# First head group of an attention layer: who rounds the weights, who takes the rests, zero products in the waits of TensorE, and transposes ordered by tile

### Which function is being tuned?

```python
q = (x @ Wq).reshape(B, T, HQ, DH).transpose(0, 2, 1, 3)      # B 4, T 512, D 256
kv = (x @ Wkv).reshape(B, T, 2, HK, DH)
k = kv[:, :, 0].transpose(0, 2, 1, 3)
v = kv[:, :, 1].transpose(0, 2, 1, 3)
k = jnp.repeat(k, g, axis=1)                                   # g = 4
v = jnp.repeat(v, g, axis=1)
q = q * cos + _rotate_half(q) * sin
k = k * cos + _rotate_half(k) * sin
scores = jnp.einsum('bhqd,bhkd->bhqk', q, k) * scale
scores = jnp.where(causal, -jnp.inf, scores)
attn = jax.nn.softmax(scores.astype(jnp.float32), axis=-1).astype(x.dtype)
out = jnp.einsum('bhqk,bhkd->bhqd', attn, v)
out = out.transpose(0, 2, 1, 3).reshape(B, T, HQ * DH)
return out @ Wo
...
x = _layernorm(x + _L0_attn_ref(x, L0_attn_Wq, L0_attn_Wkv, L0_attn_Wo), axis=-1)
```

### Which lines change?

In group 0 ScalarE instead of VectorE rounds the weights, VectorE instead of GpSimd takes their rest, and ScalarE instead of VectorE copies the values. The weights of group 1 are rounded between the value copies of tiles 1 and 2. Zero products (128 x 128 by 128 x 512) are put in four places: 16 ahead of the wait for the rounded input, 8 ahead of the wait for the rounded weights, 6 behind the projection, 5 behind the transposes. Keys and queries are turned as each tile is ready, and no longer bank by bank after the last tile; a wait for all four value copies stands ahead of the first transpose. VectorE's wait for the constants moves behind its first rests of keys and queries.

```diff
--- before.py
+++ after.py
@@ -403,7 +403,10 @@
                         return mm
 
 
+                    pe.wait_ge(zeros_ready, 1)
+                    keep_clock(pe, s_bank[0], 16)
                     pe.wait_ge(x_rounded, 1)
+                    keep_clock(pe, s_bank[0], 8)
                     pe.wait_ge(w_rounded, 1)
                     for t in range(TT + 1):
                         if t < TT:
@@ -414,8 +417,15 @@
                         if t:
                             project_terms(0, t - 1, TERMS[1:]).then_inc(projected, 1)
                     pe.wait_ge(consts_in, 16 * CONSTS)
-                    for n in range(3):
-                        turn_qk(0, n)
+                    keep_clock(pe, s_bank[0], 6)
+                    pe.wait_ge(v_read, TT)
+                    for t in range(TT):
+                        pe.wait_ge(qk_ready, t + 1)
+                        for n, at in enumerate((HEADS, 0, 2)):
+                            mm = pe.transpose(qk_bank[n][:, t * P:(t + 1) * P], qk[:, t, at:at + 2, :].rearrange("p h r -> p (h r)"), ident[:])
+                            if t == TT - 1:
+                                mm.then_inc(qk_turned[n], 1)
+                    keep_clock(pe, s_bank[0], 5)
                     for c in (2, 0, 1):
                         score(0, 0, c)
                     for i in range(G0):
@@ -526,9 +536,18 @@
 
                     act.wait_ge(x_in, 16)
                     act.copy(x_t[0][:], x_raw).then_inc(x_rounded, 1)
+                    round_weights(0)
+
+                    def take_first_values(t):
+                        act.wait_ge(rotated, t + 1)
+                        act.copy(v_next[:, t, :], project_bank(0, t)[:, QK_COLS:COLS]).then_inc(v_read, 1)
+
+                    for t in range(TT):
+                        take_first_values(t)
+                        if t == 1:
+                            round_weights(1)
                     for n in range(3):
                         round_qk(0, n)
-                    round_weights(1)
                     exp(0, 0, 2)
                     for i in range(G0):
                         exp(i, 0, 0)
@@ -586,7 +605,8 @@
                         dve.tensor_tensor(by_cos, src, cos, ALU.mult)
                         dve.tensor_tensor(by_sin[:, :, 0:hd], src[:, :, hd:DH], sin_lo, ALU.mult)
                         dve.tensor_tensor(by_sin[:, :, hd:DH], src[:, :, 0:hd], sin_hi, ALU.mult).then_inc(rotated, 1)
-                        dve.tensor_copy(v_next[:, t, :], project_bank(i, t)[:, QK_COLS:COLS]).then_inc(v_read, 1)
+                        if i:
+                            dve.tensor_copy(v_next[:, t, :], project_bank(i, t)[:, QK_COLS:COLS]).then_inc(v_read, 1)
 
                     def maxima(i, h, c):
                         dve.wait_ge(scored[c], i * HEADS + h + 1)
@@ -630,16 +650,16 @@
                     dve.memset(half[:], -0.5)
                     dve.memset(mask_rows[:, 0:T - P], 0.0)
 
-                    dve.wait_ge(w_in[0], 16)
-                    dve.tensor_copy(w_qkv[0][:, 0], w_raw[:, 0]).then_inc(w_rounded, 1)
                     dve.wait_ge(x_rounded, 1)
                     dve.tensor_tensor(x_t[1][:], x_raw, x_t[0][:].bitcast(F32), ALU.subtract).then_inc(x_t_ready, 1)
-                    dve.wait_ge(consts_in, 16 * CONSTS)
+                    dve.wait_ge(w_rounded, 1)
+                    dve.tensor_tensor(w_qkv[1][:, 0], w_raw[:, 0], w_qkv[0][:, 0].bitcast(F32), ALU.subtract).then_inc(w_split, 1)
                     dve.wait_ge(rope_in, 16)
                     for t in range(TT):
                         take_qk(0, t)
                     for n in range(2):
                         rest_qk(0, n)
+                    dve.wait_ge(consts_in, 16 * CONSTS)
                     maxima(0, 0, 2)
                     maxima(0, 0, 0)
                     for i in range(G0):
@@ -760,7 +780,6 @@
                             pool.sem_inc(dp_mixed_ready, 1)
 
                     prepare = [(scale_down, 0), (scale_down, 1)] + [(butterfly, s, w) for s in range(3) for w in range(2)]
-                    rest_weights(0)
                     for t in range(TT):
                         add_rotated(0, t)
                     rest_weights(1)
```

### What does the profiler show before the change?

One profiled execution on the slowest core, in us unless ns is written; L12 is line 12 of the kernel. 1 busy time (PEld: TensorE's weight loads), 2 busy tenths in 40 slices (PEclk: granted clock), 3 DMA queues, 4 the chain that ended last, 5 costly groups with the idle time before them and its releaser, 6 DMA issues. The chain is left out here.

```text
span 353.3 us, 6892 instructions; the slowest of 8 cores (349.6 to 353.3 us)
## 1 busy us (share of the span) xinstructions
PE 328.4 (93%) x2226; PEld 273.7 (77%) x2226; DVE 235.3 (67%) x734; ACT 209.7 (59%) x548; POOL 164.7 (47%) x210
## 2 busy tenths in 40 slices
PE   1679999999999999999999999899999899998993
PEld 1669879698787978879697877777898776768993
DVE  2466889888897988989854024274356777743985
ACT  2075888969788897878965200374514788812430
POOL 2534345177576586656120101028855797410431
PEclk9957999999999999999999999999999999999999
DMA  7109901111000000100000000400353114000000
GB/s 222 60 3 321 275 2 45 32 46 32 0 8 26 2 32 0 33 0 2 31 3 0 3 0 0 150 1 0 121 170 94 51 61 121 0 2 0 4 2 30
DMA packets 6515, 17.51 MB, mean 50 GB/s; under 512 B 1488, under 2 KB 2128, under 8 KB 6096
## 3 DMA queue, kind: packets, MB, share of 16 engines
q1 hardware_dynamic: 6480, 17.07, 15.8%
HBM read 16.81 MB, written 0.26 MB: 48 GB/s over the span
## 5 line engine op out<-in xcount | busy, mean ns | idle before, releaser
L513 ACT ACTIVATE a_probs<-bank,a_nmax 128x256 f32<-128x256 f32 (+3 forms) x128 | 66.8, 530 | 11.8 <-DVE a_nmax L596 9.5
L596 DVE CUSTOM_DVE_ANT_0 bank<-bank,mask_rows 128x256 f32<-128x256 f32 (+3 forms) x128 | 60.9, 508 | 11.9 <-PE bank L352 11.6
L352 PE MATMUL bank<-a_k_t,a_q_t 128*128 128x256 f32 (+2 forms) x256 | 63.6, 358 | 1.1 <-DVE a_q_t L626 0.6
L521 ACT COPY a_probs_t<-bank 128x512 f32<-128x512 f32 x64 | 36.6, 589 | 26.0 <-PE bank L368 25.7
L317 PE MATMUL bank<-a_w_qkv,x_t 128*128 128x384 f32 x192 | 43.1, 365 | 8.9 <-DVE a_w_qkv L634 7.2
L368 PE MATMUL bank<-ident,a_probs 128*128 128x128 f32 x320 | 50.0, 276 | 0.0
L317 PEld LDWEIGHTS bank<-a_w_qkv,x_t 128*128 128x128 f32 x192 | 35.6, 205 | 10.6 <-issue 8.0
L352 PEld LDWEIGHTS bank<-a_k_t,a_q_t 128*128 128x128 f32 x256 | 40.4, 198 | 4.1 <-issue 2.1
L713 POOL TENSOR_TENSOR a_qk<-a_q_cos,a_q_sin 128x320 f32<-128x320 f32 x32 | 27.9, 872 | 32.6 <-DVE a_q_sin L588 32.3
L368 PEld LDWEIGHTS bank<-ident,a_probs 128*128 128x128 f32 x320 | 39.2, 142 | 4.9 <-ACT a_probs L513 1.3
L388 PE MATMUL bank<-a_probs_t,a_v 128*64 128x512 f32 (+3 forms) x256 | 38.0, 439 | 0.8 <-ACT a_spread L525 0.7
(11 more groups left out here) (162 smaller groups left out, 635.6 us busy)
## 6 DMA issues: line engine op xcount, KB each, us to landing
a_w_raw<-in_w_qkv SPq DMA_DIRECT2D x8, 384.0 KB, 4.2
w_raw<-in_w_experts SPq DMA_DIRECT2D x5, 512.0 KB, 3.6
a_ug_raw<-in_w_ug SPq DMA_DIRECT2D x8, 256.0 KB, 2.8
a_w_out<-in_w_o SPq DMA_DIRECT2D x1, 2048.0 KB, 13.4
raw_room<-in_w_experts SPq DMA_DIRECT2D x4, 512.0 KB, 5.7
down<-in_w_dp SPq DMA_DIRECT2D x1, 1024.0 KB, 5.2
raw_room<-in_w_qk SPq DMA_DIRECT2D x1, 1024.0 KB, 5.9
a_o_t<-in_x_cols SPq DMA_DIRECT2D x1, 512.0 KB, 3.9
```

The source lines that it names most:

```text
L352: mm = pe.matmul(s_bank[c][:, col:col + wide], q_t[:, h, t * P:(t + 1) * P], k_t[m][:, 0:wide], start=(m == 0 and (t, col) == tiles[0]), s ...
L513: e = act.activation(probs[:, h % 2, PROB_AT[t]:PROB_AT[t] + w], s_bank[c][:, col:col + w], ACT.Exp, bias=nmax[:, h % 2, s:s + 1], scale=- ...
L521: act.copy(probs_t[:, h, 512 * c:512 * (c + 1)], t_bank[c][:]).then_inc(taken[c], 1)
L596: m = dve.tensor_tensor_reduce(at, at, mask_rows[:, T - (t + 1) * P:], -1.0, -MASKED, ALU.add, ALU.min, nmax[:, h % 2, s:s + 1])
```

### What were the times without the change?

| | |
|---|---|
| median of 3 runs | 354.74 us (354.33 to 355.38) |
| profiled execution | 355.09 us, span of its slowest core (core 5) 353.3 us |
| spans of the 8 cores | 349.6 to 353.3 us |
| PE (TensorE) busy | 328.4 us, 93% of the span |
| DVE (VectorE) busy | 235.3 us, 67% |
| ACT (ScalarE) busy | 209.7 us, 59% |
| POOL (GpSimd) busy | 164.7 us, 47% |

### What happened to the run time?

Faster: a run takes 1.1% less time than it did.

The kernel took 351.25 us (median of 6 runs, 350.82 to 352.08), against 355.06 us before beside it: ratio 0.9893, with a 95% interval of 0.9874 to 0.9912. That is 3.8 us faster. The forecast was 5.9 us, and its range ended at 351.2 us. In a few executions of some kernels the cores of one die ran at a clearly lower clock (one took 396.89 us), and all times and ratios in this document are of the other executions.

What follows compares the result with a forecast made beforehand. A serial chain from landed weights to first scores was taken to bound the kernel's start; core 5 was to gain 3.4 (start) + 3.4 (clock) = 6.8 us, counted as 5.9 for the slowest core: 348.8 us, between 346.6 and 351.2.

Steps and rivals of the forecast that it cites:

- the clock term: On core 5, all 13 us at half clock won back: about 4.6 us, 1.2 counted with the transposes, leaving 3.4 us.
- its worst case: Zero products at half clock throughout hold the projection, and the clock still falls in the sparse scores: about 356 us; slower 0.02.
- a late projection: Part of the strongest way to end slower: zero products at half clock hold the projection until about 11.4 us.
- The price of the clock: Core 5 against core 3: 0.015 less mean clock, 10.6 us more at half clock, taken to cost 3.7 us.
- The start on core 5: From landed weights to first scores on core 5: first scores at 18.4 us instead of 21.77, a gain of 3.4 us.
- the step from 6.8 us on core 5 to 5.9 us for the slowest core: Whole kernel: the slowest core sets the metric and other cores lost less at half clock, so 5.9 us counted, not 6.8.
- VectorE's rest: Group 0's weights' rest on VectorE: about 0.9 us for 768 columns, ready near 8.4 us instead of 9.9.
- keep up with the projection: Rotated tiles: without the value copy VectorE keeps up, and GpSimd ends its last tile near 16.2 us instead of 18.2.

### Why the prediction missed: the start went as forecast, the clock fell a second time

The first scores are TensorE's first products of keys and queries. Behind them TensorE is busy nearly throughout, so a core's span is the start of its first scores plus the length of the rest.

- **Main cause of the measured gain: the first scores start earlier.** In the profiled executions they do on every core, by 3.2 us as a mean of the cores (22.0 to 18.8 us), and what follows them is 0.5 us shorter as a mean. The slowest core's span went from 353.3 to 349.1 us, 2.6 us by its start and 1.6 us by the rest. With the zero products alone the kernel was 2.9 us faster than before and the mean start was 20.3 us; with the moved work alone it was 2.1 us and 20.1 us; with both 3.8 us and 18.8 us.
- **The step that failed: the clock term.** The forecast took all of core 5's loss at half clock as won back, 3.4 us behind the first scores. Measured there: the time from the first scores to the end fell from 331.5 to 329.7 us, 1.8 us. The clock stayed up to the first scores as forecast, but the scores themselves are sparse. On core 3, the slowest, TensorE was busy 0.76 of 2 us between 20 and 22 us and 1.10 of 2 us between 22 and 24, and from 24 to 28 us the granted clock was 0.57. It fell like this on four of eight cores. A core on which it fell took 329.7 to 329.9 us from its first scores to the end, a core on which it didn't 328.2 to 328.3.
- **What shows it.** With 13 more zero products in those gaps the clock stayed at 1.00 on all eight cores, and they took 328.2 to 328.5 us behind the first scores. The starts stayed as in the changed kernel (18.1 to 19.3 us), and the kernel took 349.60 us, 1.65 us less than the changed kernel. By the ratios to the kernel before, 0.9832 instead of 0.9893, it is 2.2 us less, and the gain is then 6.0 us, where the forecast had 5.9. So the second fall accounts for most of the miss, and by the ratios for all of it.
- The forecast named a fall of the clock in the sparse scores only as part of its worst case, together with a late projection. It happened without the other half of that case, and should have been a term of the sum. The profile before had the sign: on cores 0 and 1 the clock held through the wait ahead of the transposes and fell only in the scores, at 22 to 26 us. These are the stretches of core 0 in the kernel before:

```profile
22.00:24.00 2.00, 1.12 (x7) 0.71 (x5) 1.81 (x8) 1.84 (x7) 0.90 (x1) 1.00 0.00 0
24.00:26.00 2.00, 1.34 (x5) 1.10 (x6) 1.91 (x5) 2.00 (x7) 2.00 (x6) 0.55 0.00 0
```

- The Trainium skill, page "TensorE: Matmul & The Clock Gate", Part 1, puts it so: the slow state is the default, and "activity releases the throttle". By that, zero products at one place keep nothing up at the next. The runs agree: those ahead of the first scores left gaps of 0.92, 1.25 and 0.90 us on core 3 from the first scores on, and the clock fell behind them.
- **What stays open.** A gap of this kind doesn't always bring the fall. Core 2 began its scores 0.02 us behind core 3, had the same busy times within 0.01 us, and kept its clock, and before the change cores 2, 3, 6 and 7 passed their first scores without a new fall. No run shows what decides it.
- **The price of the clock was read from the wrong difference.** The forecast took the 3.7 us between the spans of cores 5 and 3 as the price of 10.6 us at half clock. Of these, 0.7 us were the later start of core 5 (21.77 against 21.09 us), and only 3.0 us came behind the first scores. The term came to 3.4 us all the same, and 331.5 less 328.2, so 3.3 us, was to be won there. That the size fits is partly luck.
- **The start on core 5 came out, its steps less so.** The forecast was 18.4 us, and 18.31 us were measured. The zero products held TensorE until 8.27 us (forecast 8.5), the 24 projection products took 4.5 us (forecast 5.2), and GpSimd ended its last tile at 15.71 us (forecast 16.2). From there to the first scores it took 2.60 us where the forecast had 2.2. The two errors nearly cancel.
- **The slowest core starts later than core 5, and this was covered by the step from 6.8 us on core 5 to 5.9 us for the slowest core.** On core 3 the zero products ran until 9.16 us, though the weights were rounded at 6.64, and its first scores came at 19.20 us. But 19.20 + 328.2 gives 347.4 us, which is the span before, 353.3 us, less the forecast 5.9. Fewer zero products did not help: with 8 fewer ahead of the projection, four cores began their scores at 17.1 to 17.9 us, others still at 18.9 to 19.8, and the kernel took 351.06 us, the same within the intervals. On cores 2 and 7 of the changed kernel the weights were rounded only at 8.8 to 8.9 us, which bounds the start as well.
- **Single parts.** VectorE's rest was put at 0.9 us, and took 0.95. With the rest back on GpSimd the ratio to the kernel before was 0.9922 instead of 0.9893, about 1.0 us, but the intervals overlap. Without the copies of the values VectorE was to keep up with the projection; with them back on it the ratio was 0.9894, so they carry nothing that shows. From GpSimd's last addition to the first scores took 2.6 us with transposes by tile, and 2.9 us with zero products alone and transposes bank by bank, the same on all eight cores, so that order is worth about 0.3 us. It wasn't run by itself.

### What carries over to other kernels?

Write each core's span as the start of its dense stretch plus the length of that stretch: two numbers per core showed what eight spans hid. Zero products kept the clock up for the work right behind them and not through the next sparse stretch, so look for that stretch before counting the clock as won. A fall that hits only some of the cores still sets the time when the slowest is among them, as it was here with four of eight, so count it in full.

### What did the runs show of the hardware that was not expected?

The profile's granted clock was 1.00 between 2 and 7 us on core 3, yet the zero products there ran at the lower level: their weight loads start 0.43 us apart, and then nine come within 1.87 us, 0.21 us each. The first row is the stretch, the others are the loads.

```profile
2.00:7.00 5.00, 5.00 (x13) 1.76 (x12) 1.07 (x1) 1.79 (x3) 0.00 (x0) 1.00 0.97 254
...
5.86 0.15 PEld L132 LDWEIGHTS bank<-zeros 128*128 128x128 bf16 x1 [0.28 <-issue]
...
6.29 0.15 PEld L132 LDWEIGHTS bank<-zeros 128*128 128x128 bf16 x1 [0.28 <-issue]
...
6.71 0.15 PEld L132 LDWEIGHTS bank<-zeros 128*128 128x128 bf16 x1 [0.28 <-issue]
...
7.14 1.87 PEld L132 LDWEIGHTS bank<-zeros 128*128 128x128 bf16 x9 [0.28 <-issue]
```

At the start of this program the distance between products tells the level, and the granted clock doesn't. All cores began at 1.19 us, and the 24 products took 7.02 us on core 1 and 8.32 us on core 3, which by estimate is six more at the lower level (1.30 us more, at 0.21 us more for each). The Trainium skill, page "TensorE: Matmul & The Clock Gate", Part 1, says that the number of slow products at the start varies from run to run of the same kernel; here it varies between the cores of one execution.

GpSimd's subtraction of two 128 x 768 tiles took 1.82 us alone, 2.12 us with 0.45 us of VectorE's subtraction beside it (7.31 to 7.76), and 2.72 us with 1.05 us beside it (7.16 to 8.21). It is longer by 0.30 and 0.90 us, which is most of the overlap. The Trainium skill, page "SBUF — State Buffer", "Who interferes with whom", says that a VectorE instruction with two inputs in SBUF contends with a GpSimd instruction that reads SBUF. These three durations agree.
